# A recurrent Runge-Kutta kernel: pre in two halves, and two VectorE sums of stage 2 moved to ScalarE and GpSimd

### Which function is being tuned?

```python
def _derivative(q, p, drive, coupling, bias):
    i_couple = jnp.tanh(q) @ coupling.T
    dq = q - q ** 3 / 3.0 - p + drive + i_couple + bias
    dp = EPSILON * (q + ALPHA - BETA * p)
    return (dq, dp)

def _rk4_step(q, p, drive, coupling, bias):
    dq1, dp1 = _derivative(q, p, drive, coupling, bias)
    dq2, dp2 = _derivative(q + 0.5 * DT * dq1, p + 0.5 * DT * dp1, drive, coupling, bias)
    dq3, dp3 = _derivative(q + 0.5 * DT * dq2, p + 0.5 * DT * dp2, drive, coupling, bias)
    dq4, dp4 = _derivative(q + DT * dq3, p + DT * dp3, drive, coupling, bias)
    q_next = q + DT / 6.0 * (dq1 + 2 * dq2 + 2 * dq3 + dq4)
    p_next = p + DT / 6.0 * (dp1 + 2 * dp2 + 2 * dp3 + dp4)
    ...
    return (q_next, p_next)      # both clipped to +-CLAMP

(_, _), q_trace = jax.lax.scan(scan_fn, (q0, p0), drive)   # 256 steps
x = x + q_trace
```

### What was edited?

The semaphore of pre becomes a pair, and pre is made by two sums over 128x32 in place of one over 128x64. The closing sum of the first half waits for the first half of pre and for its matmuls; that of the second half waits for its matmuls and then for the second half of pre. In stage 2 VectorE no longer makes v2 (q2 scaled, plus q1_v) and base3 (q2 scaled, plus z). In their place ScalarE makes two scaled copies of q2 out of PSUM (q2_v, q2_x), GpSimd adds q1_v and then q2_v to rz in two sums in place of one, and makes base3 as z + q2_x. The small closing sum of stage 2 waits for q2_x, as it overwrites q in PSUM.

```diff
@@ -124,7 +124,7 @@
         r0 = sb("r0", [P, J, B])[:, :, :]
         r_new = sb("r_new", [P, J, B])[:, :, :]
         names = ("m_r", "e_r", "y_r", "m_q", "y_q", "e0", "e2", "base0", "base0_up", "lz", "base1", "b2", "base2", "e3", "eq",
-                 "yi", "rz", "rv", "q1_m", "q1_v", "q1_c", "v2", "z", "base3")
+                 "yi", "rz", "rv", "q1_m", "q1_v", "q1_c", "q2_v", "q2_x", "ru", "z", "base3")
         t = {name: sb(name, [P, J, B])[:, :, :] for name in names}
 
         g_banks = [[ps("g_ps0"), ps("g_ps0_odd")], [ps("g_ps1")]]
@@ -152,7 +152,7 @@
         y_turned, y_ready = sem("y_turned"), sem("y_ready")
 
         rough_ready, q_ready, th_ready, tf_ready = sems("rough_ready"), sems("q_ready"), sems("th_ready"), sems("tf_ready")
-        tl_ready, a_ready, pre_ready, coupled = sems("tl_ready"), sem("a_ready"), sem("pre_ready"), sems("coupled")
+        tl_ready, a_ready, pre_ready, coupled = sems("tl_ready"), sem("a_ready"), sems("pre_ready"), sems("coupled")
         sq_ready = sem("sq_ready")
         q_clipped, r_clipped = sem("q_clipped"), sem("r_clipped")
         m_r_ready, e_r_ready, y_r_ready = sem("m_r_ready"), sem("e_r_ready"), sem("y_r_ready")
@@ -162,7 +162,7 @@
         e0_ready, e2_ready, lz_ready, b2_ready, e3_ready = (sem(f"{n}_ready") for n in ("e0", "e2", "lz", "b2", "e3"))
         base_ready = [sem(f"base{k}_ready") for k in range(K)]
         yi_ready, rz_ready, rv_ready, rn_ready = sem("yi_ready"), sem("rz_ready"), sem("rv_ready"), sem("rn_ready")
-        v2_ready = sem("v2_ready")
+        ru_ready, q2_v_ready, q2_x_ready = sem("ru_ready"), sem("q2_v_ready"), sem("q2_x_ready")
 
         def half(ap, h):
             return ap[:, h * HJ:(h + 1) * HJ, :]
@@ -340,6 +340,9 @@
                 scaled(t["q1_v"], t["q1_c"], R_GAIN[2]).then_inc(q1_v_ready, 1)
                 act.wait_ge(eq_ready, step + 1)
                 scaled(t["z"], t["eq"], THIRD).then_inc(z_ready, 1)
+                act.wait_ge(a_ready, n + 3)
+                scaled(t["q2_v"], q_ps, R_GAIN[3]).then_inc(q2_v_ready, 1)
+                scaled(t["q2_x"], q_ps, Q2_SHARE).then_inc(q2_x_ready, 1)
                 if s == 4 and c + 1 < NCH:
                     take_x(c + 1, 2)
 
@@ -396,9 +399,16 @@
                 if step + 1 < T:
                     pool.wait_ge(yi_ready, m)
                     add(t["rz"], r0, t["yi"], rz_ready)
-                    pool.wait_ge(v2_ready, m)
+                    pool.wait_ge(q1_v_ready, m)
                     pool.wait_ge(rz_ready, m)
-                    add(t["rv"], t["rz"], t["v2"], rv_ready)
+                    add(t["ru"], t["rz"], t["q1_v"], ru_ready)
+                    pool.wait_ge(q2_v_ready, m)
+                    pool.wait_ge(ru_ready, m)
+                    add(t["rv"], t["ru"], t["q2_v"], rv_ready)
+                pool.wait_ge(q2_x_ready, m)
+                pool.wait_ge(z_ready, m)
+                add(t["base3"], t["z"], t["q2_x"], base_ready[3])
+                if step + 1 < T:
                     pool.wait_ge(rn_ready, m)
                     pool.tensor_scalar(r0, r_new, r_bounds[:, 0:1], r_bounds[:, 1:2], ALU.min,
                                        ALU.max).then_inc(r_clipped, 1)
@@ -480,16 +490,20 @@
                 on, ready = ((t["base0_up"], base0_up_ready), (t["base1"], base_ready[1]), (t["base2"], base_ready[2]),
                              (t["base3"], base_ready[3]))[k]
                 dve.wait_ge(ready, step + 1)
-                dve.scalar_tensor_tensor(pre, a_ps, LAST_CUBE if k == K - 1 else -H * G_TIMES[k] / 3.0, on, ALU.mult,
-                                         ALU.add).then_inc(pre_ready, 1)
+                for h in range(2):
+                    dve.scalar_tensor_tensor(half(pre, h), half(a_ps, h), LAST_CUBE if k == K - 1 else -H * G_TIMES[k] / 3.0,
+                                             half(on, h), ALU.mult, ALU.add).then_inc(pre_ready[h], 1)
 
             def with_q(dst, by, addend, ready):
                 dve.scalar_tensor_tensor(dst, q_ps, by, addend, ALU.mult, ALU.add).then_inc(ready, 1)
 
             def close_large(n, k, h):
                 if h == 0:
-                    dve.wait_ge(pre_ready, n + 1)
-                dve.wait_ge(coupled[h], n + 1)
+                    dve.wait_ge(pre_ready[0], n + 1)
+                    dve.wait_ge(coupled[0], n + 1)
+                else:
+                    dve.wait_ge(coupled[1], n + 1)
+                    dve.wait_ge(pre_ready[1], n + 1)
                 dve.scalar_tensor_tensor(half(rough, h), g_ps(n, h)[:, :, 0, :], G_TIMES[k], half(pre, h),
                                          ALU.mult, ALU.add).then_inc(rough_ready[h], 1)
 
@@ -497,6 +511,8 @@
                 dve.wait_ge(rough_ready[h], n + 2)
                 if k == 1 and h == 0:
                     dve.wait_ge(q1_c_ready, step + 1)
+                if k == 2 and h == 0:
+                    dve.wait_ge(q2_x_ready, step + 1)
                 dst = half(q_raw, h) if k == K - 1 else half(q_ps, h)
                 dve.scalar_tensor_tensor(dst, g_ps(n, h)[:, :, 1, :], G_TIMES[k] / LO, half(rough, h), ALU.mult,
                                          ALU.add).then_inc(q_ready[h], 1)
@@ -525,16 +541,10 @@
                     if k == 0:
                         first_base(step)
                     cubic(n, k, step)
-                    if k == 2 and step + 1 < T:
-                        dve.wait_ge(q1_v_ready, step + 1)
-                        with_q(t["v2"], R_GAIN[3], t["q1_v"], v2_ready)
                     if k == 3 and step + 1 < T:
                         dve.wait_ge(rv_ready, step + 1)
                         with_q(r_new, R_GAIN[4], t["rv"], rn_ready)
                     prepare(n, k, step)
-                    if k == 2:
-                        dve.wait_ge(z_ready, step + 1)
-                        with_q(t["base3"], Q2_SHARE, t["z"], base_ready[3])
                     close_large(n, k, 0)
                     close_large(n, k, 1)
                     close_small(n, k, step, 0)
```

### What does the profiler show before the change?

One profiled execution on the slowest core, in us unless ns is written; L12 is line 12 of the kernel. 1 busy time (PEld: TensorE's weight loads), 2 busy tenths in 40 slices (PEclk: granted clock), 3 DMA queues, 4 the chain that ended last, 5 costly groups with the idle time before them and its releaser, 6 DMA issues.

```text
span 1605.2 us, 93243 instructions
## 1 busy us (share of the span) xinstructions
PE 1197.8 (75%) x33045; PEld 1032.6 (64%) x33045; DVE 1421.0 (89%) x11685; ACT 1099.9 (69%) x7553; POOL 1025.1 (64%) x3331
## 2 busy tenths in 40 slices
PE   3777777777777777777777777777777777777776
PEld 3666666666666666666666666666666666666665
DVE  7888998888888989888888888888898988888987
ACT  3677667776667776676766676667777666767675
POOL 2666666666666666666666666666666666666664
DMA  1000000000000000000000000000000000000000
GB/s 48 4 17 17 17 9 12 17 17 17 17 4 17 17 17 17 9 12 17 17 17 17 4 17 17 17 17 5 16 17 17 17 17 4 17 17 17 10 5 15
DMA packets 9741, 23.82 MB, mean 15 GB/s; under 512 B 548, under 2 KB 552, under 8 KB 9272
## 3 DMA queue, kind: packets, MB, share of 16 engines
q1 hardware_dynamic: 9272, 17.86, 4.2%
HBM read 9.47 MB, written 8.39 MB: 11 GB/s over the span
## 4 chain that ended last, share of the span: by engine, by line
DVE 66%; ACT 22%; issue 11%; DMA 0%; PE 0%; DVEq 0%; POOL 0%
ACT t_hilo L302 15%; DVE rough L493 15%; DVE t_hilo L460 13%; DVE pre L483 12%; DVE tf_ps L475 5%; ACT tf_ps L305 4%; DVE q_all L455 4%; DVE r_new L487 3%; DVE q_raw L501 3%; DVE tf_ps L473 3%; DVE y_nat L510 2%; DVE t_lo_top L460 2%; DVE q_ps L501 2%; ACT hd L290 1%; ACT q_m L297 0%
## 5 line engine op out<-in xcount | busy, mean ns | idle before, releaser
L242 PE MATMUL g_ps<-t_hilo,w_lo 128*128 128x16 f16 x12288 | 550.3, 175 | 177.4 <-ACT t_hilo L302 162.1
L302 ACT ACTIVATE t_hilo<-rough 128x32 f16<-128x32 f32 x2048 | 374.8, 227 | 395.3 <-DVE rough L493 363.1
L242 PEld LDWEIGHTS g_ps<-t_hilo,w_lo 128*128 128x128 f16 x12288 | 449.7, 105 | 256.3 <-ACT t_hilo L302 249.1
L247 PE MATMUL g_ps<-t_hilo,w_hi 128*128 128x32 f16 x12288 | 505.6, 189 | 0.0
L247 PEld LDWEIGHTS g_ps<-t_hilo,w_hi 128*128 128x128 f16 x12288 | 409.3, 105 | 8.1
L242 PE MATMUL g_ps_odd<-t_hilo,w_lo 128*128 128x16 f16 x4096 | 251.8, 177 | 206.0 <-ACT t_hilo L302 199.1
L460 DVE CUSTOM_DVE_ANT_1 t_hilo<-tf_ps,t_hilo 128x32 f16<-128x32 f32 x2048 | 307.4, 188 | 99.6 <-ACT tf_ps L305 34.3
L242 PEld LDWEIGHTS g_ps_odd<-t_hilo,w_lo 128*128 128x128 f16 x4096 | 188.8, 106 | 282.7 <-ACT t_hilo L302 282.7
L403 POOL TENSOR_SCALAR r<-r_new,r_bounds 128x64 f32<-128x64 f32 x255 | 100.2, 393 | 301.8 <-DVE r_new L487 301.8
L493 DVE SCALAR_TENSOR_TENSOR rough<-g_ps,pre 128x32 f32<-128x32 f32 x1536 | 254.4, 188 | 11.7 <-issue 1.8
L305 ACT ACTIVATE tf_ps<-q_ps 128x32 f32<-128x32 f32 x1536 | 209.8, 180 | 1.0 <-DVE q_ps L501 0.8
(11 more groups left out here) (81 smaller groups left out, 2283.2 us busy)
## 6 DMA issues: line engine op xcount, KB each, us to landing
x_nat<-in_x SPq DMA_DIRECT2D x32, 256.0 KB
out<-y_nat SPq DMA_DIRECT2D x32, 256.0 KB
c_nat<-in_L_cond_coupling SPq DMA_DIRECT2D x1, 1024.0 KB, 5.4
cond_nat<-in_cond SPq DMA_DIRECT2D x1, 32.0 KB, 5.2
bias_nat<-in_L_cond_bias SPq DMA_DIRECT2D x1, 2.0 KB
```

Of the source, the lines that this page charges most:

```text
L242: return pe.matmul(g_ps(n, j // HJ)[:, j % HJ, 1, :], w_lo[:, k, j * P:(j + 1) * P], t_hilo[n % 2][:, k, 0, :], start=(j % HJ == 0 and k = ...
L247: return pe.matmul(g_ps(n, j // HJ)[:, j % HJ, :, :], w_hi[:, k, j * P:(j + 1) * P], t_hilo[n % 2][:, k, :, :], start=False, stop=(k == J ...
L302: act.activation(t_hi(n, h), half(rough, h), ACT.Tanh, scale=one_over_s).then_inc(th_ready[h], 1)
```

### How long did it take before?

| what | before |
| --- | --- |
| time, median of 3 runs (lowest to highest) | 1607.56 us (1607.19 to 1608.16) |
| the profiled execution: time, span | 1607.27 us, 1605.2 us |
| granted TensorE clock (1 is full) | 1.0 |
| VectorE (DVE) busy | 1421.0 us, 89% |
| TensorE (PE) busy | 1197.8 us, 75% |
| ScalarE (ACT) busy | 1099.9 us, 69% |
| GpSimd (POOL) busy | 1025.1 us, 64% |
| pre, L483, 128x64 | 768 + 256 times, mean 218 ns in the group of 768 |
| rough of a half, L493, 128x32 | mean 188 ns |
| ScalarE copy q_m, L297, 128x64 | mean 224 ns |
| GpSimd sum rv, L362, 128x64 | mean 319 ns |

### What did the forecast say?

VectorE and TensorE compete to start each stage's closing sums; VectorE ends last in stage 0, TensorE holds the others. 256 steps times 0.03 us takes 7.7 us off 1607.56: about 1600 us, range 1594 to 1608.

### Faster or slower?

The kernel now needs 0.71% more time.

The changed kernel takes 1618.90 us (median of 4 runs, 1618.69 to 1619.52), the kernel before 1607.63 us. The ratio is 1.0071, with a 95% interval of 1.0053 to 1.0088. It is slower by 11.3 us, where a gain of 7.7 us was forecast.

A forecast was written before the change was run, and what follows sets the result against it.

The forecast's parts named there:

- both rough halves should start about 0.03 us earlier: Stage 0, VectorE: pre's second half hides behind its first, so both closing sums start about 0.03 us earlier, 7.7 us in all.
- The rival named: Rough's second half, three TensorE-bound stages: second wait costs some 0.02 us each, 15 us in all, near 1615 us; slower 0.12.
- No gain in stages 1 to 3: Stages 1 to 3: TensorE holds rough's second half, so VectorE's lost sums and earlier first half count for nothing.
- room for the moved sums on ScalarE and GpSimd: ScalarE's two copies fit its wait before the stage-3 tanh; GpSimd's sums have most of a stage to spare.

### Why was the prediction wrong?

The prediction said about 1600 us, range 1594 to 1608; the change took 1618.9, against 1607.63 before. Two things made the loss: 5.1 us come from stage 0, by the order of two waits there, and 6.6 us from stalls of VectorE at every 128th of its instructions.

**The main cause.** In stage 0, the one stage that VectorE ends, the second closing sum (rough of the second half) waits for TensorE and for the second half of pre. The wait for pre's half clears last, and as the second of two waits it is an instruction of its own ahead of the sum. The sum then starts 0.104 us after that half's end, where a sum that carries its only late wait itself starts 0.034 us after it. So the second closing starts 1.213 us after the clip of q that begins the step, where it started at 1.187. With the order of those two waits swapped in stage 0 alone it started at 1.172, and the kernel took 1608.94 us in place of 1618.9.

**The step that failed: "both rough halves should start about 0.03 us earlier".** It held for the first closing sum of stage 0: 1.045 us after the clip for 1.078. The second came 0.026 us later. The rest of the step hangs on the second, so 256 steps times 0.03 us, a gain of 7.7 us, became a loss of 5.1 us in the undisturbed steps, those without a stall (6.108 us for 6.088). With the two waits swapped the second sum started 0.015 us earlier than before, the undisturbed step was 6.067 us, and so 5.4 us of the gain were there; stalls took them back.

**The rival named was the right one in the wrong place.** The prediction said that the second wait on that closing could cost 0.02 us in each of the stages that TensorE holds. There it costs nothing: the late wait, for TensorE, is the one on the sum itself, and these stages take 1.480 us from closing to closing in both kernels. In stage 0, where the second wait is the late one, it costs 0.041 us, by the swap.

**What the sum left out: VectorE's instructions, waits included.** A step grew from 56.8 to 63.8 of them. VectorE stalls at every 128th, and steps that hold one carry nearly all the time above the undisturbed step: 19.8 us in the changed kernel, 13.2 before, 6.6 us of the loss. The time came where the new instructions went: 69 of the 127 places fall into the closing stretch, from pre to q, and carry 16.8 us, where it was 49 of 113 with 9.0 us. That instructions can cost in this way by their number and place alone was shown apart: waits that were met long ago, four in a step, put into the kernel before left the undisturbed step at 6.088 us, and yet it took 5.2 us more (1613.14 us); in its trace the stalls grew by 4.2 us. The same waits made the changed kernel 5.4 us slower (1624.34).

The Trainium skill, "Runtime: NRT & Kernel Launch", section "Instruction fetch mechanics", says that an engine's instructions are refilled in blocks of 16 KiB, 256 instructions, and that the cost of crossing one is mostly hidden. The trace agrees on one instruction queue, with 258 packets and 4.23 MB, 16,384 bytes each. On the other it differs: the change's 3,327 instructions came with 26 more packets of 8,192 bytes there (237 for 211), which is 64 bytes for an instruction and 128 in a packet. In cost it differs too: 48 of the changed kernel's 127 crossings cost under 0.02 us, but 37 made a step longer by 0.30 us or more. The measurement decides. That the refill causes the stall is argued from this match of 128 with 128, and from the time: a packet of that queue starts 0.66 us (median) after the counted instruction, where from a moment taken at random the next one is 3.9 us away. As the packet starts after the stall has ended, VectorE didn't wait for that packet; what in the refill would hold it is not shown.

**What held.** No gain in stages 1 to 3, and room for the moved sums on ScalarE and GpSimd: with the two sums of stage 2 moved and pre left whole the kernel took 1609.16 us, within 0.2% of before. With pre in halves and VectorE's base3 sum kept ahead of the closing it took 1626.6 us.

**What stays open.** A stall cost 0.11 us on average before, 0.15 in the changed kernel, 0.20 with four met waits more. The number of instructions doesn't set this alone: the kernel with the halves alone has 129 places and 15.5 us in them, and the one with the moved sums alone has the fewest, 111, and 15.6 us. The place does: in the closing stretch a stall cost 0.24 us on average in the changed kernel, at the splits of stages 1 to 3 about 0.01. Those splits became dear, 0.17 to 0.21 us, with met waits ahead of them. Why the same kind of place costs more in one kernel than in another (0.18 us in the closing stretch before) is not shown.

### What carries over to other kernels?

Where an instruction needs two semaphores, let the one that clears last sit on the instruction, and the one that is met early be the separate wait; look at the trace for which is which in each stage. Splitting a sum to overlap its halves started the first closing 0.033 us earlier here, the second 0.015 us with the waits in the better order; the order in which the change had them put it 0.041 us later than that. In a loop that one engine's stream paces, count that engine's instructions, waits included, and see into which stretch of the loop they go.

### What did the hardware show that was not expected?

A separate wait instruction was followed by its sum 0.066 us later (806.278 to 806.344), also in the kernel before, where TensorE's half was late (808.446 to 808.511). VectorE stalled at every 128th of its instructions, at the same count in both kernels, and a packet of 8,192 bytes on an instruction queue started 0.66 us (median) after that instruction. Four met waits in a step of 6.09 us cost 5.2 us over 256 steps, though they stand where VectorE is idle and left the steps without a stall as long as before.
